# Another table of places for the steps of the second layer

## The chip, the cores and the metric

The kernel is one program on one core of a Trainium2 chip. The metric is the device time of one execution, in microseconds. A core has five engines that run side by side, each with its own queue of instructions worked off in order: TensorE (PE; its weight loads are listed as PEld), VectorE (DVE), ScalarE (ACT), GpSimd (POOL) and SyncE (SP), which here only starts DMA transfers. They wait for one another by semaphores.

## The reference

Sixteen sequences of 1024 tokens of width 256 go through two layers. The first has a gated running average, a feed-forward net and a routed mixture of 16 experts. The second, which the change touches, is this (cut; `l` is 1024, `H` 16 heads, `K` 31 taps):

```python
h = _layernorm(x) * (1 + ca) + sa
avg = jnp.cumsum(x, axis=1) / jnp.arange(1, l + 1)[None, :, None]      # x is h here
pc = ci @ W_pe + b_pe                                # ci: avg by head, 16 wide
dyn, gate = (pc[..., :K], pc[..., K:])
energy = stt + jax.nn.sigmoid(gate) * dyn
w = jax.nn.softmax(energy, axis=-1)
for kk in range(K):
    out = out + w[:, :, kk:kk + 1] * padded[:, kk:kk + l, :]
v = conv_loc @ W_fc.T + residual
v = (v - mu) / jnp.sqrt(var + EPS) * gamma + beta
x = x + ga * v
h = _layernorm(x) * (1 + cb) + sb
x = x + gb * (relu(h @ W1 + b1) @ W2 + b2)           # inner width 1024
```

## The kernel before

The program has three stages with a meeting of all engines between them: retention and feed-forward of layer 0, the experts, and all of layer one. Only the last is touched.

Layer one works a batch (one sequence) at a time, in four overlapping stages. A batch's steps are written in one list, `PLACES_D`, in units of slots, 16 slots to a batch. A place of 45.12 means slot 13.12 with a lag of 2: the step of batch b stands there while the list is at batch b+2. So at any time a batch's feed-forward (lag 3), the convolution of the next (lag 2), the softmax of the one behind it (lag 1) and the loading of the one behind that (lag 0) are mixed. `order_d` sorts the steps by slot, `ordered` walks over them, and each engine's function picks from the same list the steps that have its part. The order on an engine is thus fixed by the numbers alone; when a step runs is set by semaphores.

The steps, with the lines of the profile:

- `load`, `share`, `join`, `add_in`, `stats_in`, `root_in`, `norm_in`: SyncE loads a half batch (L1590, L1593), ScalarE scales the experts' result (L1732), GpSimd multiplies it by a row (L1694), VectorE adds it (L1857) and takes the statistics (L621), GpSimd the root (L1679), ScalarE normalises (L1739).
- `turn_in`, `average`: TensorE transposes (L127), ScalarE copies (L1748), VectorE scans (L1878, L1880).
- `kernel_product`, `gated`, `energies`, `exponentials`, `softmax`, for 8 chunks of 128 tokens: TensorE L1992 and L1997, ScalarE's tanh L1759, VectorE L1886, GpSimd L1720, VectorE L1892 and L1894, ScalarE's exp L1767, VectorE L1899 to L1905. SyncE sends the weights to memory as a band matrix (L1643) and reads it back (L1613).
- `window_turn` and `convolve`, 11 tiles of 96 tokens: TensorE L127 and L2017, ScalarE L1779 and L1787. `mix`, 8 chunks: TensorE L2026 and L2028.
- `center_mid` (VectorE L1912 to L1922), `root_mid` (GpSimd L1679), `residual_mid` (VectorE L1929), `stats_x3`, `root_x3`, `norm_x3`, `turn_mid` (TensorE L127, ScalarE L1797 and L1803, VectorE L1943).
- the feed-forward: for each half batch (512 tokens) and each of 8 slices of 128 inner columns `l1_expand` (TensorE L2046, 6 matmuls; ScalarE's relu L1809), `l1_split` (ScalarE's cast to the high half, L1816), `l1_low` (VectorE's low half, L1948), `l1_contract` (TensorE L2060, 12 matmuls, behind L2056 for slice 0). A contraction waits for its slice's low half. Then `gain_out` (L1957) and `result` (L1963).

The feed-forward runs with numbers split in a high and a low part of type fp32r; convolution, mix and transposes are plain f32. Results of TensorE go to eight banks of its output memory. Two hold the contraction; the other six are handed out by `timed_banks`: it walks over the steps by place and gives each the bank that comes free first, taking a bank as held for so many slots (`BANKS_D`: how many banks, how many slots). TensorE waits at a bank until its last user's reader has signalled.

The wait that the residual has, and what GpSimd does ahead of it, are set by the order of `join` and `root_mid` in the same list:

```python
elif name == "residual_mid":
    n = 2 * b + args[0]
    v.wait_ge(s("l1_root_mid"), n + 1)
```

Of the kernel before, what the change touches and what calls it, by code (L numbers as in the profile page):

```python
# [1446 lines left out]


PLACES_D = {
    "l1_split": 0.93, "l1_low": 1.02, "l1_contract": 2.52, "share": (4.26, 12.81), "load": (3.13, 10.85), "join": (5.49, 13.54),  # L1450
    "add_in": (5.95, 13.21), "stats_in": (6.07, 14.42), "root_in": (7.43, 14.85), "norm_in": (7.69, 16.44), "load_bias_row": 9.19,
    "turn_in": (16.63, 17.15), "average": (17.82, 18.36), "add_row": (18.89, 22.05),
    "kernel_product": (20.08, 21.53, 22.92, 24.34, 25.76, 27.5, 28.44, 30.02), "gated": (20.08, 21.5, 22.92, 24.34, 25.6, 27.18, 28.49, 30.02),
    "energies": (20.78, 22.19, 23.75, 24.97, 26.46, 27.85, 28.75, 30.72), "exponentials": (21.07, 22.59, 23.91, 25.3, 26.62, 28.17, 29.59, 31.01),
    "softmax": (21.42, 22.9, 24.32, 26.51, 27.07, 28.5, 30, 31.42), "first_bands": 27.93, "load_gain_row": 31.25,
    "window_turn": (32.24, 33.41, 34.56, 35.72, 36.87, 38.02, 39.17, 40.32, 41.47, 42.57, 42.62),
    "convolve": (32.98, 34.34, 35.29, 36.44, 37.59, 38.74, 39.89, 41.04, 41.84, 43.29, 44.54),
    "mix": (34.81, 35.98, 37.12, 39.42, 40.5, 41.72, 43.97, 45.12), "center_mid": (34.78, 36.66, 37.04, 39.48, 40.49, 41.64, 43.67, 45.04),
    "root_mid": (40.14, 46.03), "residual_mid": (40.23, 47.07), "stats_x3": (41.56, 47.79), "root_x3": (41.87, 48.76), "norm_x3": (42.93, 49.73),
    "turn_mid": (45.28, 51.29), "load_out_row": 49.57, "gain_out": (57.43, 65.31), "result": (57.66, 65.83),  # L1460
}
# [737 lines left out]
```

How the kernel before makes its waits and increments, by code:

```python
    def take(self, pe, bank, sem, value):  # L66
        if bank in self.free:
            pe.wait_ge(*self.free[bank])
        self.free[bank] = (sem, value)
# [23 lines left out]
def inverse_root(v, step, c, scratch, variance, eps):  # L93
    x, half, t, y = (scratch[:, i, :] for i in range(4))
    v.tensor_scalar(x, variance, eps, None, ALU.add)
    v.tensor_scalar(half, variance, -0.5, -0.5 * eps, ALU.mult, ALU.add).then_inc(step, c.up())
    v.wait_ge(step, c.n)
    v.tensor_scalar(t.bitcast(I32), x.bitcast(I32), 1, None, ALU.logical_shift_right).then_inc(step, c.up())
    v.wait_ge(step, c.n)
    v.tensor_scalar(y.bitcast(I32), t.bitcast(I32), -1.0, float(0x5F3759DF), ALU.mult, ALU.add).then_inc(step, c.up())
    for _ in range(3):
        v.wait_ge(step, c.n)
        v.tensor_tensor(t, y, y, ALU.mult).then_inc(step, c.up())
        v.wait_ge(step, c.n)
        v.tensor_tensor(t, t, half, ALU.mult).then_inc(step, c.up())
        v.wait_ge(step, c.n)
        v.scalar_tensor_tensor(out=y, in0=t, scalar=1.5, in1=y, op0=ALU.add, op1=ALU.mult).then_inc(step, c.up())
    v.wait_ge(step, c.n)
    return y
# [2 lines left out]
def statistics(v, step, c, stats, moments, source, n, eps, scratch):  # L113
    for i in range(n):
        v.bn_stats(stats[:, i, :], source(i)).then_inc(step, c.up())
    v.wait_ge(step, c.n)
    for i in range(n):
        v.bn_aggr(moments[:, i, :], stats[:, i, :]).then_inc(step, c.up())
    v.wait_ge(step, c.n)
    return inverse_root(v, step, c, scratch, moments[:, 0:n, 1], eps)
```

## Time and profile before

| | us |
|---|---|
| median of 3 runs | 3599.37 (3593.02 to 3600.97) |
| the profiled execution: its time, its span | 3599.37, 3597.6 |
| TensorE busy, VectorE busy, ScalarE busy, GpSimd busy | 3298.1, 2573.4, 2029.4, 1282.5 |

The page gives each engine's busy time and the chain of work that ended last; the views behind it give waits, timelines and stretches. A group's line is the line of the kernel that issued it. In a timeline row the first number is the start and the second the duration until the end of the last instruction merged in the row; consecutive matmuls overlap, so start to start is what one costs in a full queue. A bracket gives the idle time ahead and who ended it.

### The profile page before, as it was taken

How to read it: one execution, taken by the hardware profiler on the slowest of the kernel's cores; microseconds unless marked ns; L12 is line 12 of the kernel's file. 1: busy time of each engine (PE TensorE's matmuls, PEld its weight loads, DVE VectorE, ACT ScalarE, POOL GpSimd, SP SyncE). 2: the span in 40 equal slices, each digit the busy share in tenths (PEclk: the TensorE clock that was granted, in tenths of full speed). 3: DMA queues.
4: the chain of work that ended last, by engine and by line, in shares of the span. 5: the costliest groups of instructions: out<-in, count | busy, mean ns of one | idle time of the engine just before them, and what ended most of it. 6: DMA issues, size and time to landing. Idle time of an engine off the chain costs nothing.

```text
span 3597.6 us, 66703 instructions
## 1 busy us (share of the span) xinstructions
PE 3298.1 (92%) x25034; PEld 2771.5 (77%) x25034; DVE 2573.4 (72%) x5998; ACT 2029.4 (56%) x3983; POOL 1282.5 (36%) x1081
## 2 busy tenths in 40 slices
PE   6999999999992399999999448999999999999999
PEld 4888888888872299999999336888888778888888
DVE  5777777777777744544444278888888888888864
ACT  4666666666653355555555335555555555555544
POOL 2233332333320356666666333333333333333210
PEclk8999999999995599999999769999999999999999
DMA  4322332212111344444443346656656655656541
GB/s 173 125 92 91 103 104 101 78 63 76 55 43 45 68 101 105 101 102 93 104 93 78 90 85 129 126 123 125 125 124 125 124 124 125 125 125 125 112 99 39
DMA packets 745607, 364.00 MB, mean 101 GB/s; under 512 B 551354, under 2 KB 695974, under 8 KB 745286
## 3 DMA queue, kind: packets, MB, share of 16 engines
q1 hardware_dynamic: 716614, 316.73, 35.9%
q0 software_dynamic: 28672, 43.02, 6.6%
q8 instruction: 199, 3.26, 0.4%
q14 instruction: 122, 1.00, 0.1%
HBM read 222.68 MB, written 135.92 MB: 100 GB/s over the span
## 4 chain that ended last, share of the span: by engine, by line
PE 74%; DVE 10%; ACT 5%; DMA 5%; issue 4%; POOL 1%; SPq 1%; POOLq 0%; ACTq 0%; DVEq 0%
PE bank L1442 10%; PE bank L1426 10%; PE bank L839 8%; PE bank L818 8%; PE bank L2060 7%; PE bank L2046 7%; PE bank L2017 5%; PE bank L127 5%; DMA moe<-moe_output 3%; PE bank L795 3%; PE bank L2028 2%; PE bank L1997 2%; ACT xh_ L543 2%; ACT moe L1732 1%; PE bank L1992 1%
## 5 line engine op out<-in xcount | busy, mean ns | idle before, releaser
L1720 POOL TENSOR_TENSOR energies<-energies,energy 128x496 f32<-128x496 f32 x128 | 174.3, 1362 | 671.0 <-DVE energies L1886 671.0
L1363 DVE TENSOR_TENSOR hidden_low<-bank,hidden_high 128x512 fp32r<-128x512 f32 x256 | 176.8, 691 | 315.4 <-ACT hidden_high L1126 267.1
L710 DVE TENSOR_TENSOR gT_low<-bank,gT_high 128x512 fp32r<-128x512 f32 x256 | 173.3, 688 | 211.8 <-ACT gT_high L590 211.8
L584 ACT ACTIVATE bank<-bank,b 128x512 f32<-128x512 f32 x256 | 170.2, 665 | 272.5 <-PE bank L818 269.5
L1119 ACT ACTIVATE bank<-bank,fc_bias 128x512 f32<-128x512 f32 x256 | 170.1, 664 | 268.3 <-PE bank L1426 242.5
L2060 PE MATMUL bank<-l_w_high,l_hidden_low 128*128 128x256 f32 x1024 | 308.2, 301 | 3.1 <-DVE l_hidden_low L1948 2.2
L839 PE MATMUL bank<-w_high,gT_low 128*128 128x256 f32 x1024 | 308.5, 301 | 2.1 <-DVE gT_low L710 2.1
L1809 ACT ACTIVATE bank<-bank,l_b 128x512 f32<-128x512 f32 x256 | 169.5, 662 | 228.7 <-PE bank L2046 228.6
L2017 PE MATMUL bank<-bandT,window 128*32 128x96 f32 x5632 | 270.3, 343 | 21.5 <-issue 19.4
L839 PE MATMUL bank<-w_high,gT_high 128*128 128x256 f32 x1024 | 289.3, 282 | 0.0
L839 PE MATMUL bank<-w_low,gT_high 128*128 128x256 f32 x1024 | 289.1, 282 | 0.0
L2060 PE MATMUL bank<-l_w_high,l_hidden_high 128*128 128x256 f32 x1024 | 285.5, 279 | 0.0
L2060 PE MATMUL bank<-l_w_low,l_hidden_high 128*128 128x256 f32 x1024 | 285.4, 279 | 0.0
L2017 PEld LDWEIGHTS bank<-bandT,window 128*32 128x32 f32 x5632 | 188.1, 123 | 84.7 <-issue 61.3
L1049 POOL DMA_INDIRECT moe_output<-ys,idx x128 | 212.3, 1659 | 71.3 <-issue 38.1
L2046 PE MATMUL bank<-h4T_high,l_w_low 128*128 128x512 f32 x512 | 224.3, 438 | 12.2 <-DVE h4T_low L1943 6.4
L1948 DVE TENSOR_TENSOR l_hidden_low<-bank,l_hidden_high 128x512 fp32r<-128x512 f32 x256 | 173.9, 684 | 74.9 <-ACT l_hidden_high L1816 74.9
L2060 PEld LDWEIGHTS bank<-l_w_high,l_hidden_low 128*128 128x128 f32 x1024 | 192.3, 188 | 29.4 <-issue 15.8
L818 PE MATMUL bank<-hT_high,w_low 128*128 128x512 f32 x512 | 205.9, 402 | 2.8 <-POOL hT_low L518 2.8
L839 PEld LDWEIGHTS bank<-w_high,gT_low 128*128 128x128 f32 x1024 | 194.9, 190 | 15.3 <-issue 7.2
L839 PEld LDWEIGHTS bank<-w_low,gT_high 128*128 128x128 f32 x1024 | 195.3, 191 | 12.4 <-issue 7.2
L2046 PE MATMUL bank<-h4T_low,l_w_high 128*128 128x512 f32 x512 | 202.8, 396 | 0.0
(326 smaller groups left out, 10602.4 us busy)
## 6 DMA issues: line engine op xcount, KB each, us to landing
bandT<-bands SPq DMA_DIRECT2D x352, 240.0 KB, 3.9
fc_full<-in_L_ffn_fc_wT SPq DMA_DIRECT2D x32, 1024.0 KB
bands<-zeros SPq DMA_DIRECT2D x22, 768.0 KB, 8.0
x<-in_L_attn_x SPq DMA_DIRECT2D x32, 512.0 KB, 6.0
moe_output<-zeros SPq DMA_DIRECT2D x32, 512.0 KB, 6.7
x_after_retention<-x SPq DMA_DIRECT2D x32, 512.0 KB, 3.0
moe_input_and_gates<-xn SPq DMA_DIRECT2D x32, 512.0 KB, 4.1
x<-x_after_retention SPq DMA_DIRECT2D x32, 512.0 KB, 4.8
```

What stands on the lines that cost most here:

```text
L127: t = pe.transpose(bank[:, i * rows:(i + 1) * rows], source(i), ident[0:rows, 0:rows])
L818: m = pe.matmul(bank[:, :], w, h, start=k + j == 0, stop=k == KD - 1 and j == 2)
L839: m = pe.matmul(out, x, w, start=False, stop=f == KF - 1 and j == 2 and c % 2 == 1)
L1049: e.indirect_dma_start(K.moe_dram, bass.IndirectOffsetOnAxis(ap=t.idx[i % 4][:, n:n + 1], axis=0), t.ys[i % 2][:, n, :], None, compute_op= ...
L1363: v.tensor_tensor(t.hidden.low[:, n % SLICES, :], K.banks[t.bank["expand", i, f, 0]][:, :], t.hidden.high[:, n % SLICES, :], ALU.subtract) ...
L1426: m = pe.matmul(bank[:, :], w, y, start=k + j == 0, stop=k == KD - 1 and j == 2)
L1442: p = pe.matmul(y_chunk(K, ch), y, w, start=False, stop=f == KF - 1 and j == 2 and ch % 2 == 1)
L1720: e.tensor_tensor(e1[:, :, :], e1[:, :, :], t.energy[:, :, :], ALU.add).then_inc(s("full_energy"), 1)
L1948: v.tensor_tensor(t.hidden.low[:, m % SLICES_D, :], K.banks[t.bank["l1_expand", b, half, f, 0]][:, :], t.hidden.high[:, m % SLICES_D, :], ...
L2017: m = pe.matmul(bank[32 * g:32 * (g + 1), k * TT:(k + 1) * TT], t.window[n % 2][:, pair, odd, :], t.bandT[n % 2][:, :, g // 2 * H // 2 + k ...
L2046: m = pe.matmul(bank[:, :], w, x, start=k + j == 0, stop=k == KD - 1 and j == 2)
L2060: p = pe.matmul(K.banks[6 + ch // 2][:, left:left + D], x, w, start=False, stop=f == KF - 1 and j == 2 and ch % 2 == 1)
```

## The change

The numbers of `PLACES_D` and the hold times of `BANKS_D` are replaced by others. Nothing else changes; the new `BANKS_D` takes two lines less, so that from there on a line of the new kernel has a number two lower (L1946 for L1948). The lines that the prediction speaks of:

```diff
-    "l1_split": 0.93, "l1_low": 1.02, "l1_contract": 2.52, "share": (4.26, 12.81), "load": (3.13, 10.85), "join": (5.49, 13.54),
+    "l1_split": 0.75, "l1_low": 1.02, "l1_contract": 2.15, "share": (4.71, 12.86), "load": (3.0, 10.8), "join": (5.43, 13.4),
...
-    "root_mid": (40.14, 46.03), "residual_mid": (40.23, 47.07), "stats_x3": (41.56, 47.79), "root_x3": (41.87, 48.76), "norm_x3": (42.93, 49.73),
+    "root_mid": (40.72, 45.83), "residual_mid": (39.65, 45.4), "stats_x3": (41.31, 47.15), "root_x3": (41.93, 48.25), "norm_x3": (43.58, 49.64),
...
-BANKS_D = {
-    "turn_in": (2, 0.29), "kernel_product": (2, 0.9), "window_turn": (1, 0.62), "convolve": (1, 0.45), "mix": (1, 0.76), "turn_mid": (2, 0.4),
-    "l1_expand": (1, 1.97),
-}
+BANKS_D = {"turn_in": (2, 0.5), "kernel_product": (2, 0.9), "window_turn": (1, 0.3), "convolve": (1, 0.4), "mix": (1, 0.6), "turn_mid": (2, 0.5),
+           "l1_expand": (1, 1.6)}
```

What stands on VectorE in layer one before, from low slice 4 of half 1 to low slice 5 (x_6 is the half batch that is loaded, h4T the input of the next feed-forward); energies 6 (L1892, L1894) stands directly ahead:

```order
L1948 TENSOR_TENSOR l_hidden_low<-bank,l_hidden_high 128x512
L1912 BN_STATS l_stats<-bank 128x6
L1914 BN_AGGR l_moments_mid<-l_stats 128x2
L1919 SCALAR_TENSOR_TENSOR l_v<-bank,l_moments_mid,row_gain 128x256
L1922 TENSOR_SCALAR l_var_mid<-l_moments_mid 128x4
L1857 TENSOR_TENSOR x_6<-x_6,moe 128x1024
L1943 TENSOR_TENSOR h4T_low<-l_h_full,h4T_high 128x512 x2
L1899 TENSOR_REDUCE total<-energies 128x16
L1901 RECIPROCAL total<-total 128x16
L1905 TENSOR_TENSOR w<-energies,total 128x16x31
L1886 SCALAR_TENSOR_TENSOR energies<-l_th,bank 128x496
L1948 TENSOR_TENSOR l_hidden_low<-bank,l_hidden_high 128x512
```

The same place on VectorE with the change, from the end of the centre of chunk 7 to low slice 5:

```order
L1917 SCALAR_TENSOR_TENSOR l_v<-bank,l_moments_mid,row_gain 128x256
L1920 TENSOR_SCALAR l_var_mid<-l_moments_mid 128x4
L1890 TENSOR_REDUCE top<-energies 128x16
L1892 TENSOR_TENSOR energies<-energies,top 128x496
L1927 SCALAR_TENSOR_TENSOR x_2<-l_v,l_root_mid,x_2 128x256 x4
L1941 TENSOR_TENSOR h4T_low<-l_h_full,h4T_high 128x512 x2
L1897 TENSOR_REDUCE total<-energies 128x16
L1899 RECIPROCAL total<-total 128x16
L1903 TENSOR_TENSOR w<-energies,total 128x16x31
L1855 TENSOR_TENSOR x_6<-x_6,moe 128x1024
L1884 SCALAR_TENSOR_TENSOR energies<-l_th,bank 128x496
L1946 TENSOR_TENSOR l_hidden_low<-bank,l_hidden_high 128x512
```

Energies 6 and the residual of half 1 (L1927) now stand between the centre and low slice 5; before, the residual stood behind low slice 6. Add_in has moved behind softmax 6.

What stands on ScalarE at the same place before, from the relu of slice 4 to the turn (moe<-moe,token_share is the share of half 1):

```order
L1809 ACTIVATE bank<-bank,l_b 128x512
L1767 ACTIVATE energies<-energies 128x496
L1759 ACTIVATE l_th<-bank 128x496
L1787 COPY convT<-bank 128x2x64
L1732 ACTIVATE moe<-moe,token_share 128x256 x4
L1816 CAST l_hidden_high<-bank 128x512
L1809 ACTIVATE bank<-bank,l_b 128x512
L1797 ACTIVATE l_h_full<-bank,mod_columns 128x512 x2
```

And with the change:

```order
L1807 ACTIVATE bank<-bank,l_b 128x512
L1765 ACTIVATE energies<-energies 128x496
L1785 COPY convT<-bank 128x2x64
L1757 ACTIVATE l_th<-bank 128x496
L1814 CAST l_hidden_high<-bank 128x512
L1730 ACTIVATE moe<-moe,token_share 128x256 x4
L1807 ACTIVATE bank<-bank,l_b 128x512
L1795 ACTIVATE l_h_full<-bank,mod_columns 128x512 x2
```

The tanh of kernel product 6 now follows the copy of convolution 10, and the cast of slice 4 stands ahead of the share. On GpSimd energies 6, join, root_mid and energies 7 keep their order.

What stands on TensorE there before, from the end of the expansion of slice 4 (kernel product 6, then the contraction of slice 2, of which two of 12 rows are shown):

```order
L2046 MATMUL bank<-h4T_high,l_w_high 128x512
L1992 MATMUL bank<-pe_bias,l_ones 128x496 x2
L1997 MATMUL bank<-w_pe,avgT 128x2x124 x4
L2060 MATMUL bank<-l_w_high,l_hidden_low 128x256
L2060 MATMUL bank<-l_w_low,l_hidden_high 128x256
```

And with the change, the end of that contraction, convolution 10, kernel product 6 and the start of the expansion of slice 5:

```order
L2058 MATMUL bank<-l_w_low,l_hidden_high 128x256
L2058 MATMUL bank<-l_w_high,l_hidden_high 128x256
L2015 MATMUL bank<-bandT,window 32x96 x16
L1990 MATMUL bank<-pe_bias,l_ones 128x496 x2
L1995 MATMUL bank<-w_pe,avgT 128x2x124 x4
L2044 MATMUL bank<-h4T_high,l_w_low 128x512
```

The contraction has moved ahead of the kernel product, directly behind the expansion; the kernel product has gone behind the convolution. In 151 of 256 cases a contraction now stands directly behind an expansion, before in 47.

## Rows read from the trace of the kernel before

**Rows 1.** The page: busy times (part 1) and the chain by engine (part 4).
```profile
PE 3298.1 (92%) x25034; PEld 2771.5 (77%) x25034; DVE 2573.4 (72%) x5998; ACT 2029.4 (56%) x3983; POOL 1282.5 (36%) x1081
PE 74%; DVE 10%; ACT 5%; DMA 5%; issue 4%; POOL 1%; SPq 1%; POOLq 0%; ACTq 0%; DVEq 0%
```

**Rows 2.** Stretches: busy us of PE, PEld, DVE, ACT, POOL; clock, DMA share, GB/s.
```profile
2150.40:2155.20 4.80, 4.72 (x20) 3.02 (x21) 2.15 (x6) 0.81 (x3) 4.57 (x2) 0.50 0.02 7
2600.00:2800.00 200.00, 198.76 (x1846) 161.56 (x1838) 170.52 (x340) 113.95 (x233) 61.94 (x49) 1.00 0.60 124
```

**Rows 3.** Waits, 2100 to 3597 us: total us, times, longest.
```profile
PEld bank L2060 <- DVE l_hidden_low L1948: 9.7, 24, 0.8
PE bank L2046 <- ACT convT L1787: 5.5, 8, 1.0
```

**Rows 4.** Timeline of TensorE, one batch: start, us, instruction.
```profile
2820.81 1.03 PE L2028 MATMUL bank<-w_fc,convT 128*128 128x256 f32 x4
2821.68 1.04 PE L127 MATMUL bank<-ident,l_v 128*128 128x128 f32 x8
...
2829.64 0.28 PE L2060 MATMUL bank<-l_w_high,l_hidden_low 128*128 128x256 f32 x1
...
2832.46 0.38 PE L127 MATMUL bank<-ident,avgT 128*128 128x128 f32 x2
2832.98 0.39 PE L2060 MATMUL bank<-l_w_high,l_hidden_low 128*128 128x256 f32 x1
...
2839.47 0.36 PE L2060 MATMUL bank<-l_w_high,l_hidden_low 128*128 128x256 f32 x1
...
2851.01 0.36 PE L2060 MATMUL bank<-l_w_high,l_hidden_low 128*128 128x256 f32 x1
```

**Rows 5.** Timeline of VectorE, the same batch.
```profile
2822.19 0.42 DVE L1912 BATCH_NORM_STATS2 l_stats<-bank 128x6 f32<-128x256 f32 x1
...
2823.58 1.23 DVE L1857 TENSOR_TENSOR x<-x,moe 128x1024 f32<-128x1024 f32 x1
...
2828.37 0.67 DVE L1948 TENSOR_TENSOR l_hidden_low<-bank,l_hidden_high 128x512 fp32r<-128x512 f32 x1
2828.97 1.38 DVE L621 BATCH_NORM_STATS2 l_stats<-x 128x6 f32<-128x256 f32 x4
...
2830.95 0.66 DVE L1892 TENSOR_REDUCE top<-energies 128x16 f32<-128x496 f32 x1
...
2832.24 0.68 DVE L1948 TENSOR_TENSOR l_hidden_low<-bank,l_hidden_high 128x512 fp32r<-128x512 f32 x1
2832.84 1.66 DVE L1929 SCALAR_TENSOR_TENSOR x<-l_v,l_root_mid,x 128x256 f32<-128x256 f32 x4
2834.42 0.67 DVE L1899 TENSOR_REDUCE total<-energies 128x16 f32<-128x496 f32 x1
...
2838.26 1.28 DVE L1948 TENSOR_TENSOR l_hidden_low<-bank,l_hidden_high 128x512 fp32r<-128x512 f32 x2
...
2846.97 0.68 DVE L1948 TENSOR_TENSOR l_hidden_low<-bank,l_hidden_high 128x512 fp32r<-128x512 f32 x1
```

**Rows 6.** Timeline of ScalarE: the share of half 1, the cast of slice 4.
```profile
2819.37 1.71 ACT L1732 ACTIVATE moe<-moe,token_share 128x256 f32<-128x256 f32 x4
2820.98 0.57 ACT L1816 CAST l_hidden_high<-bank 128x512 fp32r<-128x512 f32 x1
```

**Rows 7.** Timeline of GpSimd: root_mid of half 0; join, root_mid of half 1.
```profile
2787.14 1.02 POOL L1679 TENSOR_TENSOR l_root_mid<-l_var_mid,l_minus_half 128x4 f32<-128x4 f32 x1 [0.75 <-DVE l_var_mid L1922]
...
2821.16 2.39 POOL L1694 TENSOR_TENSOR moe<-moe,row_in 128x1024 f32<-128x1024 f32 x1 [2.04 <-ACT moe L1732]
2823.65 2.03 POOL L1679 TENSOR_TENSOR l_root_mid<-l_var_mid,l_minus_half 128x4 f32<-128x4 f32 x1
```

**Rows 8.** Timeline of TensorE in the fill: the mix behind a gap.
```profile
2150.48 0.69 PE L2026 MATMUL bank<-ident,h3T 128*128 128x128 f32 x2 [3.77 <-ACT convT L1787]
2150.96 1.91 PE L2028 MATMUL bank<-w_fc,convT 128*128 128x256 f32 x4
```

More of the change, by code:

```diff
@@ L1449 @@
 PLACES_D = {
-    "l1_split": 0.93, "l1_low": 1.02, "l1_contract": 2.52, "share": (4.26, 12.81), "load": (3.13, 10.85), "join": (5.49, 13.54),
-    "add_in": (5.95, 13.21), "stats_in": (6.07, 14.42), "root_in": (7.43, 14.85), "norm_in": (7.69, 16.44), "load_bias_row": 9.19,
-    "turn_in": (16.63, 17.15), "average": (17.82, 18.36), "add_row": (18.89, 22.05),
-    "kernel_product": (20.08, 21.53, 22.92, 24.34, 25.76, 27.5, 28.44, 30.02), "gated": (20.08, 21.5, 22.92, 24.34, 25.6, 27.18, 28.49, 30.02),
@@ L1454 @@
[L1454 to L1458, printed above, removed]
@@ L1459 @@
-    "root_mid": (40.14, 46.03), "residual_mid": (40.23, 47.07), "stats_x3": (41.56, 47.79), "root_x3": (41.87, 48.76), "norm_x3": (42.93, 49.73),
-    "turn_mid": (45.28, 51.29), "load_out_row": 49.57, "gain_out": (57.43, 65.31), "result": (57.66, 65.83),
+    "l1_split": 0.75, "l1_low": 1.02, "l1_contract": 2.15, "share": (4.71, 12.86), "load": (3.0, 10.8), "join": (5.43, 13.4),
+    "add_in": (6.18, 14.02), "stats_in": (6.62, 14.52), "root_in": (7.45, 15.35), "norm_in": (8.37, 16.29), "load_bias_row": 14.95,
@@ new lines @@
+    "turn_in": (16.69, 17.21), "average": (17.96, 18.31), "add_row": (18.1, 21.21),
+    "kernel_product": (20.08, 21.5, 22.92, 24.34, 25.76, 27.5, 28.6, 30.02), "gated": (20.08, 21.5, 22.92, 24.34, 25.76, 27.18, 28.6, 30.02),
+    "energies": (20.78, 22.19, 23.62, 25.04, 26.46, 27.88, 29.3, 30.72), "exponentials": (21.07, 22.49, 23.91, 25.33, 26.75, 28.17, 29.59, 31.01),
+    "softmax": (21.48, 22.9, 24.32, 26.51, 27.16, 28.58, 30.0, 31.42), "first_bands": 24.66, "load_gain_row": 31.09,
+    "window_turn": (32.26, 33.43, 34.58, 35.74, 36.89, 38.04, 39.19, 40.34, 41.49, 42.59, 42.64),
@@ L1461 @@
+    "convolve": (32.98, 34.13, 35.29, 36.44, 37.59, 38.74, 39.89, 41.04, 41.84, 43.29, 44.44),
+    "mix": (34.81, 35.97, 37.12, 39.42, 40.57, 41.72, 43.97, 45.12), "center_mid": (34.74, 35.89, 37.04, 39.34, 40.49, 41.64, 43.67, 45.04),
+    "root_mid": (40.72, 45.83), "residual_mid": (39.65, 45.4), "stats_x3": (41.31, 47.15), "root_x3": (41.93, 48.25), "norm_x3": (43.58, 49.64),
+    "turn_mid": (45.55, 50.81), "load_out_row": 50.34, "gain_out": (57.65, 65.12), "result": (58.13, 66.13),
 }
```

## The prediction

> **What bounds the kernel now.** I read the page first. TensorE is busy for 92% of the span and holds 74% of the chain that ended last, VectorE is busy for 72% [rows 1]. The table of stretches then shows the layer-one stage that the change touches: in a full stretch of 200 us TensorE works for 198.8, at the full granted clock of 1.00, and VectorE for 170.5 [rows 2]. So in the full pipeline every microsecond that TensorE loses is paid for, and there are at most 1.2 us in 200 to win. The list of waits says for what it stops: the low halves of the hidden slices, which VectorE makes (9.7 us at the weight load), and the convolution copies of ScalarE (5.5 us) [rows 3]. These are small, so what decides is how much slack the late inputs have. For that I laid the timelines of TensorE, VectorE, ScalarE and GpSimd over one another for one batch (2780 to 2870 us).
>
> The place with the least slack is the end of half 1. TensorE ends the mix of chunk 7 and starts the turn at 2821.68; contraction slice 5 of half 1 starts at 2829.64, slice 6 at 2832.98, slice 7 at 2839.47 [rows 4]. VectorE ends the low half for slice 5 at 2828.37 + 0.67 = 2829.04 and for slice 6 at 2832.24 + 0.68 = 2832.92 [rows 5]. The slack is 0.6 us for slice 5, none for slice 6, and for slice 7 (low half ended 2838.94 by the next row) 0.5. The least of the others, by the same subtraction, is slice 1 of half 0: 2851.01 - 2847.65 = 3.4 [rows 4, 5]. VectorE runs without a gap from 2822.19 to 2832.24 [rows 5]: this is a chain in which an instruction put ahead of slice 5 delays it by its whole length.
>
> **The change, part by part.** It is a table of places, so no instruction is added or removed; what counts is which ones pass which.
>
> *VectorE, end of half 1.* From chunk 7's centre to low slice 5, VectorE before runs: centre and variance (2822.19 to 2823.58, 1.39), add_in, turn_mid's low, softmax 6 and gated 7 (2823.58 to 2828.37, 4.79), low 5 (0.67): together 6.85 [rows 5]. The change puts two steps between them. Energies 6 comes behind the centre instead of ahead of it; one such pair takes 2830.95 to 2832.24 = 1.29 [rows 5]. The residual comes forward from behind low 6; it takes 2832.84 to 2834.42 = 1.58 [rows 5]. That is 2.87 us more.
> *A new wait.* The residual needs root_mid of the same half, and GpSimd makes that behind join, which needs ScalarE's share. Before, share runs 2819.37 to 2821.08, join 2821.16 to 2823.55 and root_mid 2823.65 to 2825.68 [rows 7], and the residual, at 2832.84, never sees them. Now kernel product 6 and the cast of slice 4 stand ahead of the share. On TensorE the product comes behind the contraction and convolution 10, ending about 2818.9; the gate (as wide as a cast), the cast, 0.57, and the share, 1.71 [rows 6], end near 2821.7, join (2.39) near 2824.1, root_mid near 2825.2 if it takes 1.02 as it does for half 0 [rows 7]. The mix of chunk 7 ends at 2820.81 + 1.03 = 2821.84 [rows 4], in the new order near 2821.7, and low slice 4 is by then done, since its cast no longer waits for the share; so VectorE is through with centre and energies 6 at 2821.7 + 1.39 + 1.29 = 2824.4. It waits 0.9 us or, with semaphore steps, 1.0. The residual blocks everything on VectorE behind it: turn_mid, softmax 6, add_in, gated 7 and low 5. Low 5 then ends at 2821.7 + 6.85 + 2.87 + 1.0 = 2832.4. TensorE comes to contraction 5 at about 2829.4 (the same groups stand between, one handover cheaper): it stands 3.0 us.
> *Slice 6.* Between low 5 and low 6 stand the input statistics and energies 7 as before: 2829.04 to 2832.92, 3.88 us [rows 5]. TensorE has a contraction and an expansion to do meanwhile, 2832.46 - 2829.64 = 2.82 us [rows 4]; before, also a window turn. So it stands 3.88 - 2.82 = 1.1 us, less the 0.3 it lost there already (2832.46 + 0.22 of issue for the turn, next at 2832.98). From low 6 to low 7 VectorE took 2838.94 - 2832.92 = 6.0 us [rows 5]; without the residual it is 4.4, while TensorE has 5 to 6 us of work up to slice 7 (before 2839.47 - 2832.98 = 6.5, less an input turn of about 1.0 that the contraction now passes, its span in [rows 4] for the turn of the same size). No third wait. The net loss is 3.0 + 1.1 - 0.3 = 3.8 us a batch.
> *How often.* Slices of batch b run beside stages of b+1, b+2 and b+3. All four exist for b = 0 to 12: 13 times, 49 us. For b = 13 there is no join and no add_in, so the chain is over 2 us shorter and the stall all but gone.
>
> *Earlier contractions* (place 2.52 to 2.15). Elsewhere they pass a convolution, a kernel product, a mix or a window turn, at most 2.8 us. Slice 1 of half 0, with the least, passes one convolution, and VectorE's result step is moved behind its low half. I cost this at nothing; if that cover failed it would be up to 1 us a batch. What it gains is fewer handovers between plain and rounded matmuls. Counted in the order lists, boundaries from f32 into fp32r work fall from 374 to 315. The first matmul of a contraction takes 0.28 behind an expansion (2829.64) and 0.39 behind a window turn (2832.98) [rows 4]: 59 x 0.11 = 6 us gained. Nothing is taken for other kinds of boundary.
> *Bank holds.* The holds only choose among six banks. I set each new taker against the release of its bank in the trace. Three pairs come out up to 0.6 us short by the old times, and in each the releasing low half now runs earlier or the taker later; cost zero, bounds 0 and 0.6 us a batch.
> *Share 0 behind convolution 3 on ScalarE.* In the trace the share, waiting for its transfer, holds the copy; that is the 5.5 us of [rows 3], and in the fill TensorE stood 3.77 us before the mix at 2150.48 [rows 8]. I take 5 us for the first.
> *Fill.* The 3.77 us are gone, but the chain through energies and softmax there runs on VectorE and GpSimd, and the first expansion of batch 0 now waits for join plus the residual rather than join plus add_in. I take 3 us gained (bounds -2 and 6).
> *SyncE.* The first band loads go ahead three softmax steps earlier, once; the bias row goes out behind softmax 6, some 3 slots ahead of its use; the input load keeps its place behind softmax 3. Nothing.
>
> **Sum.** 49 - 6 - 5 - 3 = +35 us. The profiled execution took 3599.37 us, with a span of 3597.6, and is itself the median of the runs. So 3634 us.
>
> **A rule weighed.** Root_mid takes 2.03 us in half 1, where VectorE runs add_in beside it, and 1.02 in half 0 [rows 7]. The Trainium skill, SBUF — State Buffer, "two separate sides", says that GpSimd and a VectorE instruction with two SBUF inputs take turns at one shared port, each holding it for its whole length. By that rule root_mid is short here, since VectorE stands idle for it; if it stayed at 2.03 the stall would be 1 us longer and the sum 13 us higher.
>
> **The rivals.**
> *A, the chain hides (faster).* If VectorE reached the end of half 1 with slack that the one batch doesn't show, the insertion would be absorbed, and the fewer handovers, the freed copy and the fill would be left: -14 us, 3585. For it: VectorE is idle for 15% of a full stretch [rows 2], and its steps ahead of this place run earlier. Against: the centre of chunk 7 can't start before TensorE's mix, so lateness counts from there. It decides below 0.6 us of insertion.
> *B, half of it.* Root_mid is there in time and only the 2.87 us count: 13 us less, +22, 3621.
> *C, the clock falls too.* Behind the 3.77 us gap of the fill the mix took 1.91 us where it takes 1.03 in the full pipeline [rows 4, 8]: the granted clock reads 0.50 over these 4.8 us [rows 2], 1.2 instead of 2.4 GHz. If each 3 us stall did that, some 3 us more a batch (0.9 for this mix, and two or three groups like it): +35 + 39, 3673. Against: the gap before it stood in a stretch with much other idling. The Trainium skill, TensorE: Matmul & The Clock Gate, Part 1, has the clock fall back after idling, which is what would happen here.
> *D, the losses and gains meet*: within 0.2%. It needs a loss of 0.6 to 1.6 us a batch instead of 3.8.
> The change does do what it says: the lists differ on all five engines.
>
> **How the numbers follow.** Forecast with its own range 3622 to 3650: 0.58. B 0.15. C 0.09. A 0.12. D 0.06. The difference that can be told from none is about 0.2%, 7 us. Slower 0.82, same 0.06, faster 0.12. The range takes in B's lower side and half the way to C: 3606 to 3664.
>
> **What would show it.** Right: waits of TensorE for the low halves go from 12 us to 55 or so, nearly all ahead of contraction slices 5 and 6 of half 1; VectorE has a new wait for root_mid of about 1 us at the residual; busy TensorE in a full stretch falls from 99% to 95%; waits for the convolution copy shrink; the granted clock stays 1.00. Wrong: low slice 5 ends less than 9 us behind the mix of chunk 7; waits show up in front of expansions instead (banks); or the fill moves by more than 10 us.

## The result and the profile after

The changed kernel takes 3655.86 us (median of four runs, 3650.48 to 3657.59) against 3598.10 us for the kernel before, measured beside it: a ratio of 1.0163, 95% interval 1.0150 to 1.0176. It is slower by about 58 us. The profiled executions differ by as much, with spans of 3653.3 and 3597.6 us. The line numbers of this stage are two lower in the changed kernel: L2058 is the contraction, L1946 the low half, L1920 the variance, L1692 join.

The first view is the table of stretches of the changed kernel (busy us of PE, PEld, DVE, ACT, POOL; granted clock, DMA share, GB/s). Its first row holds the two stages ahead, which the change leaves alone:

```profile
0.00:2040.00 2040.00, 1845.82 (x11818) 1593.41 (x11818) 1318.27 (x3520) 1191.62 (x2286) 831.30 (x721) 0.95 0.33 90
...
2600.00:2800.00 200.00, 193.24 (x1750) 157.07 (x1751) 165.86 (x322) 110.58 (x226) 61.38 (x47) 0.99 0.59 123
...
3200.00:3400.00 200.00, 194.25 (x1757) 158.37 (x1750) 167.81 (x332) 108.81 (x223) 57.43 (x47) 0.97 0.57 119
```

Two things differ from [rows 2]. TensorE works for 193.2 us of the stretch from 2600 to 2800 where it worked for 198.8, and the granted clock is no longer 1.00 throughout: 0.99, later 0.97. At 3200 to 3400 TensorE is busier than at 2600 to 2800 though the kernel is no faster there; slower matmuls fill the time.

The waits of the changed kernel from 2100 to 3653 us (total us, times, longest) answer to [rows 3]:

```profile
PEld bank L2058 <- DVE l_hidden_low L1946: 52.5, 32, 3.4
PE bank L2058 <- DVE l_hidden_low L1946: 40.2, 18, 2.9
PE bank L2044 <- DVE h4T_low L1941: 7.4, 1, 7.4
PE bank L2024 <- ACT convT L1785: 6.0, 4, 3.2
DVE x L1927 <- POOL l_root_mid L1677: 5.5, 3, 3.2
```

The weight load's wait for the low half went from 9.7 to 52.5 us. The wait of the expansion for the convolution copy (5.5 us before) is gone; what is left of waits for that copy stands in front of four mixes (6.0 us). The new wait of the residual for root_mid is nearly absent: three times, not thirteen.

Next the end of half 1 in one batch. TensorE of the changed kernel:

```profile
2854.97 0.40 PE L2044 MATMUL bank<-h4T_high,l_w_high 128*128 128x512 f32 x1
2858.16 0.38 PE L2058 MATMUL bank<-l_w_high,l_hidden_low 128*128 128x256 f32 x1 [2.79 <-DVE l_hidden_low L1946]
...
2860.85 0.40 PE L2044 MATMUL bank<-h4T_high,l_w_high 128*128 128x512 f32 x1
2862.04 0.39 PE L2058 MATMUL bank<-l_w_high,l_hidden_low 128*128 128x256 f32 x1 [0.79 <-DVE l_hidden_low L1946]
```

Work is issued every 0.24 us in these expansions, so TensorE was free for slice 5 at 2854.97 + 0.24 = 2855.21 and began at 2858.16: 2.95 us. By the same subtraction slice 6 costs 2862.04 - 2861.09 = 0.95 us.

VectorE over the same stretch, with GpSimd's rows behind it:

```profile
2847.44 0.43 DVE L1910 BATCH_NORM_STATS2 l_stats<-bank 128x6 f32<-128x256 f32 x1 [0.79 <-PE bank L2026]
2847.91 0.18 DVE L1912 BATCH_NORM_AGGREGATE l_moments_mid<-l_stats 128x2 f32<-128x6 f32 x1
2848.13 0.48 DVE L1917 SCALAR_TENSOR_TENSOR l_v<-bank,l_moments_mid,row_gain 128x256 f32<-128x256 f32 x1
2848.53 1.38 DVE L1920 TENSOR_SCALAR l_var_mid<-l_moments_mid 128x4 f32<-128x4 f32 x1
2849.82 0.66 DVE L1890 TENSOR_REDUCE top<-energies 128x16 f32<-128x496 f32 x1
2850.51 0.68 DVE L1892 TENSOR_TENSOR energies<-energies,top 128x496 f32<-128x496 f32 x1
2851.10 1.67 DVE L1927 SCALAR_TENSOR_TENSOR x<-l_v,l_root_mid,x 128x256 f32<-128x256 f32 x4
...
2857.43 0.68 DVE L1946 TENSOR_TENSOR l_hidden_low<-bank,l_hidden_high 128x512 fp32r<-128x512 f32 x1
...
2847.50 2.38 POOL L1692 TENSOR_TENSOR moe<-moe,row_in 128x1024 f32<-128x1024 f32 x1
2849.99 1.02 POOL L1677 TENSOR_TENSOR l_root_mid<-l_var_mid,l_minus_half 128x4 f32<-128x4 f32 x1
```

Energies 6 (L1890, L1892) and the residual (L1927) stand between the centre and low 5, as the change put them, and the residual starts without a gap. But the variance, an instruction on 128x4 numbers, takes 1.38 us. It ends when GpSimd's join ends (2847.50 + 2.38 = 2849.88). In the kernel before, the centre and variance took 1.39 us together [rows 5].

The granted clock fell behind nine of these thirteen stalls. TensorE of the changed kernel, one batch earlier, and two rows of the table of stretches around it:

```profile
2763.86 0.39 PE L2058 MATMUL bank<-l_w_high,l_hidden_low 128*128 128x256 f32 x1 [2.93 <-DVE l_hidden_low L1946]
2764.09 0.28 PE L2058 MATMUL bank<-l_w_low,l_hidden_high 128*128 128x256 f32 x1
...
2764.52 0.41 PE L2058 MATMUL bank<-l_w_low,l_hidden_high 128*128 128x256 f32 x1
2764.74 0.41 PE L2058 MATMUL bank<-l_w_high,l_hidden_high 128*128 128x256 f32 x1
...
2766.66 0.63 PE L2044 MATMUL bank<-h4T_low,l_w_high 128*128 128x512 f32 x1
...
2768.31 0.28 PE L2058 MATMUL bank<-l_w_high,l_hidden_low 128*128 128x256 f32 x1
...
2752.00:2760.00 8.00, 8.00 (x56) 6.87 (x56) 7.11 (x14) 6.54 (x13) 4.33 (x3) 1.00 0.76 120
...
2764.00:2768.00 4.00, 4.00 (x17) 3.67 (x18) 3.90 (x15) 0.88 (x2) 1.74 (x3) 0.57 0.61 100
```

Behind the 2.93 us stall a contraction matmul comes every 0.21 us instead of every 0.12, the expansion's take 0.63 us instead of 0.39, and the stretch from 2764 to 2768 reads 0.57, so most of it at 1.2 GHz instead of 2.4.

What that costs is less than it looks, and the joins of half 1, one a batch, show it. Before, they come every 90.38 us (2279.79 to 3364.38, twelve periods); after, every 94.22 us (2284.00 to 3414.59). From slice 5 to slice 5 the four periods of the changed kernel that follow a stall without a fall of the clock are 93.56 to 93.98 us long, mean 93.76; those behind one are 93.8 to 94.3, and the two where it stayed down for twice as long are 95.4 and 95.5. In the batch above slice 6 starts at 2768.31 with no wait: the slow matmuls ate up the 0.95 us that TensorE would have stood there. So the clock costs 94.22 - 93.76 = 0.46 us a batch, some 6 us in all 13.

The gap of 55.7 us between the spans thus splits into 4.2 us up to the first of these joins (1.9 of them when the first expansion starts, 2199.88 against 2198.03), 12 x 3.84 = 46 us, and 5.5 us behind the last.

### The profile page after: what moved, and what is told of

Its sections match the earlier page's. It is cut to its first block, busy times and chain, and to the rows that moved or that the text cites. A ratio compares the mean times of both kernels' runs of the same rounds, so it can differ in the third digit from the quotient of the medians.

```text
span 3653.3 us, 66703 instructions
## 1 busy us (share of the span) xinstructions
PE 3317.5 (91%) x25034; PEld 2791.3 (76%) x25034; DVE 2592.2 (71%) x5998; ACT 2033.4 (56%) x3983; POOL 1278.7 (35%) x1081
## 4 chain that ended last, share of the span: by engine, by line
PE 81%; DVE 8%; ACT 4%; issue 3%; POOL 2%; DMA 1%; SPq 1%; POOLq 0%; ACTq 0%; DVEq 0%
PE bank L1442 10%; PE bank L1426 10%; PE bank L2044 9%; PE bank L2058 9%; PE bank L839 8%; PE bank L818 8%; PE bank L2015 7%; PE bank L127 5%; PE bank L795 3%; PE bank L2026 3%; PE bank L1995 2%; ACT xh_ L543 2%; PE bank L1990 1%; ACT sides L1084 1%; PE bank L2024 1%
## 5 line engine op out<-in xcount | busy, mean ns | idle before, releaser
L1718 POOL TENSOR_TENSOR energies<-energies,energy 128x496 f32<-128x496 f32 x128 | 162.0, 1266 | 788.6 <-DVE energies L1884 788.6
L2058 PE MATMUL bank<-l_w_high,l_hidden_low 128*128 128x256 f32 x1024 | 303.5, 296 | 40.2 <-DVE l_hidden_low L1946 40.2
L2058 PE MATMUL bank<-l_w_high,l_hidden_high 128*128 128x256 f32 x1024 | 289.9, 283 | 0.0
L2058 PE MATMUL bank<-l_w_low,l_hidden_high 128*128 128x256 f32 x1024 | 289.8, 283 | 0.0
L2058 PEld LDWEIGHTS bank<-l_w_high,l_hidden_low 128*128 128x128 f32 x1024 | 196.0, 191 | 69.7 <-DVE l_hidden_low L1946 52.5
L1946 DVE TENSOR_TENSOR l_hidden_low<-bank,l_hidden_high 128x512 fp32r<-128x512 f32 x256 | 174.9, 684 | 94.9 <-ACT l_hidden_high L1814 94.8
L2044 PE MATMUL bank<-h4T_high,l_w_high 128*128 128x512 f32 x512 | 205.3, 401 | 0.0
```

Of the source, the lines that this page charges most:

```text
L1946: v.tensor_tensor(t.hidden.low[:, m % SLICES_D, :], K.banks[t.bank["l1_expand", b, half, f, 0]][:, :], t.hidden.high[:, m % SLICES_D, :], ...
L2044: m = pe.matmul(bank[:, :], w, x, start=k + j == 0, stop=k == KD - 1 and j == 2)
L2058: p = pe.matmul(K.banks[6 + ch // 2][:, left:left + D], x, w, start=False, stop=f == KF - 1 and j == 2 and ch % 2 == 1)
```

## The experiments

Each edit is on the table of places. "Before" is the kernel before, run beside it, at 3597.0 to 3598.6 us.

**1. The residual back.** The changed kernel with

```
- "residual_mid": (39.65, 45.4)
+ "residual_mid": (39.65, 47.07)
```

> The changed kernel with the residual of half 1 back behind low slice 6 (place 47.07). Theory (the stall ahead of contraction slice 5 is the length of what stands ahead of low slice 5 on VectorE, and the drops of the clock follow from stalls near 3 us): the stall at slice 5 falls from 2.95 to about 1.4 us, the wait at slice 7 may take back 0.4, 13 batches x 1.2 = 16 us less, and no drop of the clock is left between 2230 and 3440 us, 17 to 19 us less: 3621 us. Rival (the drops of the clock have another cause, such as the order of matmul types): only 16 us less, 3640 us, and the granted clock still falls eight to ten times.

Measured 3634.61 us, ratio 1.0101 (1.0084 to 1.0118): 21 us less than the changed kernel, between the two expectations. TensorE in its full pipeline:

```profile
2600.00:2800.00 200.00, 194.49 (x1795) 157.54 (x1794) 170.93 (x336) 111.58 (x227) 61.72 (x50) 1.00 0.58 121
```

The clock is 1.00 again, and the stall at slice 5 is 1.44 us in every batch where it was 2.8 (by the idle times in the brackets). So the residual, 1.58 us long, accounts for half of the stall, and without it the clock holds. But 36 us of loss are left, more than energies 6 (1.29 us) and the variance can explain if the rest of the change is a gain.

**2. Energies 6 back.** The changed kernel with kernel product 6 at 28.4, its gate at 28.49 and its energies at 28.75:

```
- "kernel_product": (..., 27.5, 28.6, 30.02), "gated": (..., 27.18, 28.6, 30.02), "energies": (..., 27.88, 29.3, 30.72)
+ "kernel_product": (..., 27.5, 28.4, 30.02), "gated": (..., 27.18, 28.49, 30.02), "energies": (..., 27.88, 28.75, 30.72)
```

> The changed kernel with kernel product 6 ahead of convolution 10 and energies 6 back ahead of low slice 4 (places 28.4, 28.49, 28.75); the residual stays ahead. Theory: the chain from the centre of chunk 7 to low slice 5 is 1.29 us shorter, the stall at slice 5 is about 1.7 us, no clock drops, 17 + 18 = 35 us less: 3621 us. If the residual then waits for root_mid instead (variance held by join, root_mid behind it), the 1.29 us are lost again to that wait and the stall stays at 2.9 us: 3655 us.

Measured 3684.29 us, 1.0238 (1.0221 to 1.0255): 28 us slower than the changed kernel where I expected a gain. VectorE of this kernel, GpSimd's join, and TensorE at slice 5:

```profile
2862.23 2.77 DVE L1892 TENSOR_TENSOR energies<-energies,top 128x496 f32<-128x496 f32 x1
...
2867.88 1.68 DVE L1927 SCALAR_TENSOR_TENSOR x<-l_v,l_root_mid,x 128x256 f32<-128x256 f32 x4 [1.13 <-POOL l_root_mid L1677]
...
2862.08 2.39 POOL L1692 TENSOR_TENSOR moe<-moe,row_in 128x1024 f32<-128x1024 f32 x1 [1.27 <-ACT moe L1730]
...
2874.95 0.39 PE L2058 MATMUL bank<-l_w_high,l_hidden_low 128*128 128x256 f32 x1 [3.78 <-DVE l_hidden_low L1946]
```

The subtraction of energies 6, 0.68 us elsewhere, starts 0.15 us behind join and takes 2.77. It ends 0.5 us behind it. The clock fell behind all thirteen of these stalls of 3.8 us. This was the finding that changed my view: what VectorE loses here is decided by what lies beside join.

**3. Root_mid ahead of join**, root_mid of half 1 at 45.35 instead of 45.83:

> The changed kernel with root_mid of half 1 ahead of join on GpSimd (place 45.35 for 45.83). The trace of the changed kernel shows the variance of chunk 7 at 1.38 us beside join, where it took 0.16 to 0.30 before. Theory (VectorE's small copy-like instruction is held by join at the port that the two engines share): with join behind root_mid the variance takes 0.16 to 0.3 us, low slice 5 comes 1.1 us sooner, stall 1.85 us, 14 us less for the stalls and up to 18 for the clock: 3624 to 3642 us. Rival (it is the semaphore chain join, root_mid, residual that costs the microsecond and the variance only looks long): with root_mid first the residual is free too, the variance stays at 1.3 us and the stall shrinks by less than 0.3 us.

Measured 3674.33 us, 1.0207 (1.0190 to 1.0224), again slower than the changed kernel, by 18 us, where 14 us or more less were expected. Its trace can't be read beside these times, since the profiled execution took 12943 us. That join, pushed back, now holds energies 6 or the residual would fit, but is not shown.

**4. Both back**, the residual of experiment 1 and energies 6 of experiment 2:

> The changed kernel with both steps put back (residual behind low slice 6; kernel product 6, gated 6 and energies 6 as before). Theory: slack at slice 5 is 0.0 to 0.6 us as in the kernel before, about 49 + 18 us of loss go, and what the change gains elsewhere (fewer handovers between matmul types, convolution copy ahead of the share) shows: 3588 to 3598 us, no slower than before. Rival (the loss comes from the earlier contractions or the bank holds, not from these steps): at least 3625 us.

Measured 3641.84 us, 1.0118 (1.0102 to 1.0135), 44 us above the expectation. The subtraction took 2.80 us (at 2841.92, join from 2841.80, 2.39). VectorE's order at this place was as before; its neighbour on GpSimd was not.

**5. The contractions alone**, on the kernel before:

```
- "l1_contract": 2.52
+ "l1_contract": 2.15
```

> The kernel before with only the contractions at place 2.15 instead of 2.52. Theory of the first round (GpSimd's join holds VectorE's instructions with two inputs in SBUF: in the trace with both steps put back the subtraction of energies 6 takes 2.80 us beside join instead of 0.68): kernel product 6 now stands behind contraction slice 2 on TensorE, 1.4 us later, so energies 6 meets join, low slice 5 comes 2 to 3 us later, stall about 1.5 to 2.5 us at slices 5 to 7: +20 to +40 us, 3619 to 3639. Theory of the prediction (earlier contractions cost nothing and save handovers): -6 us, 3592.

Measured 3644.64 us, 1.0123 (1.0104 to 1.0141): 46 us slower, by one number that the prediction held for free. VectorE and GpSimd of this kernel:

```profile
2844.75 2.36 DVE L1894 TENSOR_TENSOR energies<-energies,top 128x496 f32<-128x496 f32 x1
...
2844.19 2.39 POOL L1694 TENSOR_TENSOR moe<-moe,row_in 128x1024 f32<-128x1024 f32 x1 [0.86 <-ACT moe L1732]
```

and of the kernel before the same subtraction:

```profile
2820.53 0.67 DVE L1894 TENSOR_TENSOR energies<-energies,top 128x496 f32<-128x496 f32 x1
```

Before, it ends at 2821.20 and join begins at 2821.16 [rows 7]: they just miss each other. With the contractions moved it is held in all 13 batches. Beside join of half 0 another chunk's subtraction is held as well, in 11 batches instead of five. In TensorE's old order contraction 2 of half 1 stands between kernel product 6 and convolution 10; in the new one it passes the product. So the convolution, its copy on ScalarE, the share and join come 1.5 us, one contraction, earlier against the product and against VectorE's energies of it.

**6. The same without join.** Experiment 5, with join of half 1 cut to 8 of 256 columns (so the rows of half 1 lack their gain):

```
+ w = 8 if half == 1 else D
- e.tensor_tensor(t.moe[n % 2][:, :, :], ...)
+ e.tensor_tensor(t.moe[n % 2][:, :, :w], ...)
```

> The kernel before with the contractions put earlier (2.15, as in the run that took 3644.6 us), and GpSimd's join of half 1 cut to 8 of 256 columns, so that the moe rows of half 1 aren't multiplied by their row gain. Theory: the earlier contractions cost because mix 7 and with it VectorE's subtraction of energies 6 (now 2.36 us instead of 0.67, 14 times) come to lie beside the 2.39 us join; without the join the subtraction takes 0.67 us, slice 5 and 6 don't stall, and the time is 3598 to 3610 us. Rival: the earlier contractions are bare by themselves (too little between expansion and contraction), and the time stays at 3632 to 3645 us.

Measured 3622.63 us, 1.0072 (1.0055 to 1.0089). 22 of the 47 us went, and the subtraction took 0.67 us; 25 stayed, with TensorE standing 0.3 us at slice 5 and 0.8 at slice 6. VectorE of this kernel:

```profile
2315.66 2.70 DVE L1895 TENSOR_TENSOR energies<-energies,top 128x496 f32<-128x496 f32 x1
...
2832.25 1.29 DVE L1944 TENSOR_TENSOR h4T_low<-l_h_full,h4T_high 128x512 fp32r<-128x512 f32 x2 [0.42 <-ACT h4T_high L1804]
```

So both views hold, about half each: join holding the subtraction, and the order of the contractions. The second row shows one way in which the order costs: contraction 3 now stands ahead of the turn on TensorE, and VectorE waits for the turn's high half with low 5 behind it. The other is slice 6, where the contraction has lost the window turn that stood ahead of it. With the issue time of 0.16 us added to each, and less the 0.3 us lost before, the two stalls make some 15 of the 25 us; the rest isn't located. Join of half 0 was left whole and still holds a subtraction in every batch (the first row); no stall of TensorE over 0.3 us follows there. The kernel before without join was not run, so its share in the 22 us is open. An estimate from its rows is 2 us: its variance beside join (at 2823.26) takes 0.30 us, where those away from it take 0.16, and this 13 times.

**7. The changed kernel without join** of half 1, by the same edit:

> The changed kernel with GpSimd's join of half 1 cut to 8 of 256 columns, so that the moe rows of half 1 aren't multiplied by their row gain. Theory: the variance of half 1 takes 0.16 us instead of 1.38, the stall at slice 5 falls from 3.0 to about 1.8 us, the clock doesn't fall any more, and of 3656 us 13 x 1.2 = 16 us for the stall and about 18 us for the clock go: about 3622 us (3612 to 3632). Rival: the variance was held by something else, 3650 us or more.

Measured 3628.89 us, 1.0084 (1.0067 to 1.0101): 27 us less, within the range of the theory. The variance of both halves from 2240 to 3560 us, grouped (count, busy us, mean ns), in the changed kernel

```profile
L1920 DVE TENSOR_SCALAR l_var_mid<-l_moments_mid 128x4 f32<-128x4 f32 x28 | 20.1, 718 | 0.0
```

and without join

```profile
L1921 DVE TENSOR_SCALAR l_var_mid<-l_moments_mid 128x4 f32<-128x4 f32 x29 | 4.6, 159 | 0.0
```

The group mixes the halves: that of half 0 takes 0.16 us in either kernel, that of half 1 went from 1.38 to 0.16. The stall at slice 5 fell from 2.8 us to 1.66 in the mean (1.61 to 1.86), and the clock held behind twelve of the thirteen. It fell once, behind the longest:

```profile
3215.03 0.39 PE L2059 MATMUL bank<-l_w_high,l_hidden_low 128*128 128x256 f32 x1 [1.86 <-DVE l_hidden_low L1947]
...
3216.00:3220.00 4.00, 4.00 (x18) 3.26 (x17) 3.90 (x14) 1.69 (x3) 1.22 (x2) 0.57 0.40 82
```

13 x 1.15 = 15 us are the stall and up to 6 the clock; the period of the joins went from 94.22 to 92.60 us, and the rest lies ahead of the first and behind the last of them.

**8. The contractions back in the changed kernel** (2.15 to 2.52):

> The changed kernel with the contractions at their old place, 2.52. Theory: the early contractions take what slack slice 5 had and bring the subtractions beside the join; with them back the stall at slice 5 falls to 1 to 2 us and the clock holds, 3600 to 3625 us. Rival (VectorE's order at the end of half 1 alone makes the stall, as the prediction has it): stall 3.0 at slice 5 in every batch and 3645 to 3656 us.

Measured 3656.78 us, 1.0164 (1.0147 to 1.0181), with stalls of 2.85 to 3.0 us at slice 5 in all 13 batches. The rival's time was right: in the changed kernel the place of the contractions makes no difference to the time. The chain of VectorE is so late there that it hides most of what they cost alone (experiment 5), and the 6 us that I expected of fewer handovers don't show either. But the two kernels aren't the same inside: here the clock fell behind all 13 stalls, in the changed kernel behind nine, so part of what the old place gives back may be lost to the clock. Costs of single edits don't add up here: one stall covers another.

**9. Three things back**: experiments 4 and 8 together.

> The changed kernel with three things at their old places: the residual of half 1 (47.07), the kernel product, gate and energies of slice 6, and the contractions (2.52); all other edits stay. Theory: these three carry the whole loss, and what is left is worth the share of half 0 (8.5 us faster) and small things: 3588 to 3602 us. Rival: the earlier contractions aren't the third cause, 3630 us or more, as with the first two alone (3641.8).

Measured 3632.30 us, 1.0096 (1.0079 to 1.0113): 30 us above the theory. Its rows of VectorE and GpSimd:

```profile
2835.95 2.48 DVE L1892 TENSOR_TENSOR energies<-energies,top 128x496 f32<-128x496 f32 x1
...
2840.99 0.69 DVE L1941 TENSOR_TENSOR h4T_low<-l_h_full,h4T_high 128x512 fp32r<-128x512 f32 x1 [0.80 <-ACT h4T_high L1801]
...
2835.52 2.38 POOL L1692 TENSOR_TENSOR moe<-moe,row_in 128x1024 f32<-128x1024 f32 x1 [0.98 <-ACT moe L1730]
```

The subtraction is still beside join. The reason is another line of the table: convolution 10, moved from 44.54 to 44.44, now stands ahead of contraction 2 of half 1 (the expectation of experiment 10 calls it contraction 3), and so brings join forward by the same contraction. The turn of mid of half 0, moved from 45.28 to 45.55, stands behind contraction 3, and VectorE waits 0.80 us for its high half.

**10. Five things back.** Experiment 9, with

```
- "convolve": (..., 43.29, 44.44), "turn_mid": (45.55, 50.81), "share": (4.71, 12.86)
+ "convolve": (..., 43.29, 44.54), "turn_mid": (45.28, 50.81), "share": (4.71, 12.7)
```

> The changed kernel with five things as before: contractions (2.52), the residual of half 1 (47.07), the kernel product, gate and energies of slice 6, and the last convolution (44.54) and turn of mid (45.28) with the share of half 1 (12.7) behind and ahead of the same steps as before; all other edits stay. Theory: with the first three alone (3632.3 us) the last convolution stood ahead of contraction 3, so the join began 1.5 us earlier against VectorE and held the subtraction of energies 6 for 2.48 us instead of 0.67, and the turn of mid stood behind contraction 3, so VectorE waited 0.8 us for it; with both back the subtraction takes 0.67 us, no stall is left at slices 5 and 6, and the time is 3588 to 3600 us, 32 to 44 us less. Rival: one of the other edits (places of half 0, banks, statistics) costs the rest, and the time stays above 3615 us.

Measured 3612.56 us, 1.0041 (1.0027 to 1.0055): 20 us less than experiment 9, but above the theory's range by 13. VectorE, GpSimd and TensorE of this kernel:

```profile
2823.60 0.68 DVE L1892 TENSOR_TENSOR energies<-energies,top 128x496 f32<-128x496 f32 x1
...
2827.41 1.29 DVE L1941 TENSOR_TENSOR h4T_low<-l_h_full,h4T_high 128x512 fp32r<-128x512 f32 x2 [0.74 <-ACT h4T_high L1801]
...
2824.26 2.38 POOL L1692 TENSOR_TENSOR moe<-moe,row_in 128x1024 f32<-128x1024 f32 x1 [2.06 <-ACT moe L1730]
...
2836.80 0.39 PE L2058 MATMUL bank<-l_w_high,l_hidden_low 128*128 128x256 f32 x1 [0.58 <-DVE l_hidden_low L1946]
2843.05 0.63 PE L127 MATMUL bank<-ident,moe 128*128 128x128 f32 x4 [0.55 <-DVE l_hidden_low L1946]
```

The subtraction is back at 0.68 us, and join starts as it ends. No wait is left at slice 5. What is left is 0.58 us at slice 6 and 0.55 at the next turn, which in all batches comes to 8.1 and 7.9 us by the list of waits. The kernel before has 2.2 us of waits for low halves and the 5.5 us of the expansions for the convolution copy, which this kernel doesn't have. So the waits account for some 8 of the 15.5 us between the two kernels; the rest isn't located. VectorE still waits 0.74 us for the turn. Before, add_in (1.23 us, [rows 5]) stood at this place and filled the wait; the change put it behind the turn and softmax 6 (13.21 to 14.02), so it now comes on top. That is read from the rows, not tested.

**11. Share 0 alone**, on the kernel before:

```
- "share": (4.26, 12.81)
+ "share": (4.71, 12.81)
```

> The kernel before with only the share of half 0 behind the copy of convolution 3 (place 4.71 for 4.26). Prediction's terms: 5 us less in the full pipeline, 3.8 us less of a gap in the fill of which some comes back: 3590 to 3594 us. Rival (the share delays join, and join then meets another VectorE instruction with two inputs in SBUF): no gain or up to 15 us slower.

Measured 3589.96 us, 0.9975 (0.9965 to 0.9985): 8.5 us faster than the kernel before, and faster than every other kernel here. TensorE's full stretch, against 198.76 in [rows 2]:

```profile
2600.00:2800.00 200.00, 199.69 (x1856) 162.46 (x1855) 172.24 (x348) 113.29 (x232) 63.31 (x50) 1.00 0.60 121
```

The period of the joins is 89.67 us instead of 90.38, so 0.71 us a batch.

**12. A kernel mended by the first theory**: the changed kernel with the residual (47.07), energies 6 (28.75) and root_mid (46.03) as before, kernel product 6 at 28.14, exponentials 5 at 28.1 and the share of half 1 at 12.7, but contractions, convolution 10, the turn of mid and all else as changed.

> The changed kernel with the end of half 1 as before: residual behind low slice 6, kernel product 6 right behind expansion 4 (28.14), exponentials 5 28.1, gated 28.49, energies 6 28.75, share of half 1 at 12.7, ahead of the cast. Theory (the whole loss sits in VectorE's queue there and in what join holds): energies 6 is through before join starts, low slice 5 is in time, no drops of the clock; 3585 to 3598 us. Rival (the earlier contractions elsewhere cost too): above 3610 us.

Measured 3637.71 us, 1.0102 (1.0084 to 1.0120), 40 us above the expectation. VectorE, GpSimd and TensorE of this kernel:

```profile
2837.51 0.68 DVE L1892 TENSOR_TENSOR energies<-energies,top 128x496 f32<-128x496 f32 x1
...
2842.32 1.29 DVE L1941 TENSOR_TENSOR h4T_low<-l_h_full,h4T_high 128x512 fp32r<-128x512 f32 x2 [1.85 <-ACT h4T_high L1801]
...
2837.76 2.68 POOL L1692 TENSOR_TENSOR moe<-moe,row_in 128x1024 f32<-128x1024 f32 x1 [1.66 <-ACT moe L1730]
...
2847.84 0.38 PE L2058 MATMUL bank<-l_w_high,l_hidden_low 128*128 128x256 f32 x1 [1.44 <-DVE l_hidden_low L1946]
```

Residual and energies 6 are back, and the subtraction isn't held (it starts ahead of join, and now join is the one that gets longer, 2.68 us for 2.39). Yet 39 us of loss are there, with a stall of 1.4 us at slice 5 in every batch. What VectorE loses now is a wait of 1.85 us for the high half of the turn, which stands behind contraction 3 on TensorE. So the residual, energies 6 and the hold of the subtraction aren't the whole cause: the place of the turn against the contraction is a third, as experiments 6 and 9 show with 0.4 and 0.8 us.

The new bank holds alone, on the places of the kernel before, were expected to cost nothing. They give a kernel that can't run to its end, since its engines come to wait for one another in a circle. So it has no time, what the holds cost or bring is open, and "they only choose among six banks" is not all that they do.

## Why the prediction was right or wrong

The forecast was 3634 us and the range 3606 to 3664; the time was 3656. The direction holds, and so does the main mechanism: VectorE's longer chain from the mix to low 5 stops TensorE at slice 5 of half 1, batch after batch. The size was 21 us too small, and several of the steps under it missed. The range holds the measured time by little: its upper end is said to be half the way to C, 3673, but that is 3654 counted from the forecast, or 3662 from 3650, and not 3664.

*The stall at slice 5.* Predicted 3.0 us, measured 2.95. Of its parts the 2.87 us of energies 6 and residual stand. The third, the wait of the residual for root_mid, was wrong as a place: VectorE did lose about 1 us, but at the variance, held by join, 1.38 us for 0.16. That the two sizes agree, and with them the stall to 0.05 us, is luck. Root_mid was then ready at 2851.01, 0.1 us ahead of the residual. Rival B, which left this wait out, took its 13 us off; experiment 7, which left out join, took off 27. The rule that I weighed then was the right one, turned the wrong way round: the Trainium skill, SBUF — State Buffer, "two separate sides", has the port held by whichever of the two starts first, for its whole length, and it counts VectorE's fast modes along with instructions of two SBUF inputs. I looked only at whether VectorE holds up root_mid (it didn't, 1.02 us) and not at whether join holds up VectorE. The traces agree: behind the start of a join the subtraction goes from 0.68 to between 2.36 and 2.80 us, ahead of it join goes from 2.39 to 2.68 (experiment 12), and the statistics at 2847.44 and 2847.91, beside the same join, are not held.

*Slice 6.* Predicted 1.1, measured 0.95. For slice 7 no wait was predicted and none came. Less the 0.3 us lost there before, the stalls cost 3.6 us a batch of the predicted 3.8. The sum has this stall under VectorE's chain, but it comes of the contraction, which leaves the window turn behind it: experiments 5 and 6 show 0.8 us in the bracket at slice 6, as the changed kernel does, with VectorE's order untouched. So the step that put earlier contractions at nothing stood against a cost in its own sum.

*Earlier contractions.* The step was: no cost, and 6 us gained. This is the step that failed. Alone they cost 46 us (experiment 5). In the changed kernel they come to nothing in the time (experiment 8), so their error in the sum is the 6 us that never showed. I had compared the slack of each slice with what it passes, but not asked how the work that moves back, convolution and product, shifts VectorE against GpSimd.

*The share.* 5 us predicted, 8.5 measured alone. Yet in the changed kernel a period without a fall of the clock is 93.76 - 90.38 = 3.4 us longer. Stalls of 3.6 less 0.7 for the share would give 2.9. So the share's gain and the expected handovers together brought 0.2 us a batch, or something else was lost that isn't located, and not the 0.85 that the sum took: 13 x 0.63 = 8.2 us. Against that the stalls are 0.2 us a batch shorter than predicted, 2.6 us.

*The clock.* It stood in rival C, at 3 us a batch and a chance of 0.09, and not in the sum. C was right that it falls (nine times in the changed kernel, never in the full pipeline before) and six times too high on the cost, since it left out that slow matmuls use up the stall behind them. What it missed in the sum is 6 us. The runs show how often it fell, of 13 stalls at slice 5 in each: 13 times behind 3.8 us (experiment 2), 13 behind 2.85 to 3.0 (experiment 8), nine behind 2.8 to 2.9 (the changed kernel), once behind 1.6 to 1.86 (experiment 7), never behind 1.44 (experiment 1) or 1.1 (experiment 5). I had doubted it since a stall of 3 us is short beside a batch of 90. The Trainium skill, TensorE: Matmul & The Clock Gate, Part 1, has the clock fall back after idling, and here the trace agrees, for nine of thirteen such stalls.

*The fill.* Predicted 3 us gained, since the 3.77 us of [rows 8] would be gone. In the changed kernel a mix still waits 3.22 us for the copy, at 2161.53 (with the share alone moved, experiment 11, one waits 4.96 at 2159.03), and the first expansion 7.4 us instead of 6.35: 1.9 us lost. The first row is of the kernel before, the second of the changed one:

```profile
2198.03 0.80 PE L2046 MATMUL bank<-h4T_high,l_w_low 128*128 128x512 f32 x1 [6.35 <-DVE h4T_low L1943]
```

```profile
2199.88 0.79 PE L2044 MATMUL bank<-h4T_high,l_w_low 128*128 128x512 f32 x1 [7.40 <-DVE h4T_low L1941]
```

I had freed one copy and not asked what was late next. That is 5 us.

*The last batches*, 13 to 15, were counted as free. From slice 5 of batch 12 to slice 5 of batch 15 the changed kernel takes 214.7 us (3425.26 to 3639.99), the kernel before 211.4 (3372.87 to 3584.25): 3.4 us.

Together 8.2 - 2.6 + 6 + 4.9 + 3.4 = 19.9 us, which with the 35 predicted gives 55 of the 56 between the spans.

## What to carry over

When a schedule moves, lay the engines' timelines over one another and look at which VectorE instruction lies beside each long GpSimd instruction, not only at who waits for whom: no wait shows in the trace, the held instruction just gets longer. A hold costs only where the chain has no slack: in every batch of the changed kernel `add_row` on GpSimd holds another subtraction for 2.14 us (2795.82), and TensorE doesn't stand there. Test an edit both alone and taken away from the whole: the contractions cost 46 us alone and nothing in company.
